# Inverse denominators of a linear attention: spread over partitions by DMA through DRAM and multiplied in by GpSimd

**Profile.** One profiled execution on the slowest core, in us unless ns is written; L12 is line 12 of the kernel. 1 busy time (PEld: TensorE's weight loads), 2 busy tenths in 40 slices (PEclk: granted clock), 3 DMA queues, 4 the chain that ended last, 5 costly groups with the idle time before them and its releaser, 6 DMA issues.

```text
span 7749.6 us, 147710 instructions
## 1 busy us (share of the span) xinstructions
PE 6952.8 (90%) x53876; PEld 3829.8 (49%) x53876; DVE 4854.1 (63%) x9455; ACT 3714.7 (48%) x6721; POOL 414.4 (5%) x164
## 2 busy tenths in 40 slices
PE   7998899998899998999988998889998899988897
PEld 4445555455454554544555544545455454544552
DVE  4666666656666666666666666666666666666665
ACT  4554444544445544455444454444554445544442
POOL 0000000000000000000000000000000000000000
PEclk9999999999999999999999999999999999999998
DMA  1000000000000000000000000000000000000000
GB/s 44 8 12 12 12 6 8 12 12 12 10 3 12 12 12 12 6 8 12 12 12 6 7 12 12 12 11 2 12 12 12 12 6 8 12 12 12 4 8 11
DMA packets 68401, 82.76 MB, mean 11 GB/s; under 512 B 13504, under 2 KB 66752, under 8 KB 67008
## 3 DMA queue, kind: packets, MB, share of 16 engines
q1 hardware_dynamic: 67520, 71.38, 3.5%
HBM read 19.94 MB, written 12.85 MB: 4 GB/s over the span
## 4 chain that ended last, share of the span: by engine, by line
PE 74%; DVE 13%; issue 6%; ACT 4%; SPq 1%; DMA 1%; DVEq 0%; ACTq 0%
PE lbank L587 40%; PE wbank L587 27%; PE wbank L697 5%; DVE lrs L1177 1%; DVE mx L1135 1%; SPq L563 1%; DMA xsb<-lxparts 1%; DVE qf L1234 1%; ACT qs L935 1%; PE wbank L725 1%; ACT lrs L972 1%; DVE qf L1224 1%; PE wbank L617 1%; ACT rs L928 0%; DVE vbd L1125 0%
## 5 line engine op out<-in xcount | busy, mean ns | idle before, releaser
L945 ACT ACTIVATE pts<-wbank 98x452 f32<-98x452 f32 x1024 | 556.7, 544 | 992.4 <-PE wbank L697 992.1
L587 PE MATMUL wbank<-kbd,qs 128*49 128x196 f32 x8192 | 931.8, 344 | 47.7 <-DVE pr L1137 47.7
L977 ACT ACTIVATE ex<-lbank,cst 112x512 f32<-112x512 f32 x896 | 586.6, 684 | 603.5 <-PE lbank L587 599.7
L1210 DVE SCALAR_TENSOR_TENSOR kf<-ex,lbank 112x512 f32<-112x512 f32 x896 | 592.0, 685 | 414.7 <-ACT ex L977 407.6
L1234 DVE TENSOR_TENSOR qf<-qf,lbank 128x392 f32<-128x392 f32 x1024 | 535.0, 558 | 444.7 <-PE lbank L587 435.6
L1135 DVE TENSOR_REDUCE mx<-wbank 113x8 f32<-113x392 f32 x1024 | 575.5, 562 | 289.4 <-PE wbank L587 262.9
L1026 POOL TENSOR_TENSOR kbd<-ks,cst 128x1568 f32<-128x1568 f32 x128 | 361.7, 2837 | 7053.8 <-DVE ks L1118 7053.8
L587 PEld LDWEIGHTS wbank<-kbd,qs 128*49 128x49 f32 x8192 | 488.1, 125 | 455.5 <-issue 260.4
L942 ACT ACTIVATE pr<-pr 113x392 f32<-113x392 f32 x1024 | 538.8, 526 | 350.4 <-DVE pr L1137 333.6
L984 ACT ACTIVATE ex<-lbank,cst 128x392 f32<-128x392 f32 x1024 | 552.2, 586 | 296.4 <-PE lbank L587 296.4
L1224 DVE SCALAR_TENSOR_TENSOR qf<-ex,lbank 128x392 f32<-128x392 f32 x1024 | 535.2, 559 | 227.3 <-ACT ex L984 227.3
(11 more groups left out here) (157 smaller groups left out, 10030.4 us busy)
## 6 DMA issues: line engine op xcount, KB each, us to landing
xsa<-lxparts SPq DMA_DIRECT2D x512, 49.0 KB, 1.9
xin<-x_dram SPq DMA_DIRECT2D x32, 392.0 KB, 3.9
xsb<-lxparts SPq DMA_DIRECT2D x256, 49.0 KB, 1.9
out_dram<-yo SPq DMA_DIRECT2D x32, 392.0 KB, 3.1
qf<-weights_dram SPq DMA_DIRECT2D x1, 1600.0 KB, 11.8
qf<-consts_dram SPq DMA_DIRECT2D x1, 1536.0 KB, 17.8
cst<-consts_dram SPq DMA_DIRECT2D x1, 1434.0 KB, 14.6
wts<-weights_dram SPq DMA_DIRECT2D x1, 1130.0 KB, 7.5
```

Source lines behind the costliest of these rows:

```text
L587: return nc.tensor.matmul(dst, lhsT, rhs, start=start, stop=stop)
L945: nc.scalar.activation(pts[:, u % 2, :, :], bank[0:2 * WTOK, :].rearrange("p (k q) -> p k q", k=4)[:, :, 0:PAIRQ], ACT.Copy)\
L977: nc.scalar.activation(ex[0:TILE, s[1] % 3, :], bank[0:TILE, :], ACT.Exp, bias=C("minus1", TILE)).then_inc(e_ready, 1)
L1210: V.scalar_tensor_tensor(out=kf[:, k % 4, :], in0=ex[0:TILE, k % 3, :], scalar=1.0, in1=lbank[lplace[("zk", k)][0]][0:TILE, :], op0=ALU.mi ...
```

**Timings so far.**

| | before |
|---|---|
| median of 3 runs | 7761.34 us (7752.24 to 7767.98) |
| span of the profiled execution | 7749.6 us |
| mean granted TensorE clock | 0.976 |
| busy PE (matmul) | 6952.8 us, 90% |
| busy DVE (VectorE) | 4854.1 us, 63% |
| busy ACT (ScalarE) | 3714.7 us, 48% |
| busy POOL (GpSimd) | 414.4 us, 5% |
| chain that ended last | PE 74%, DVE 13%, issue 6%, ACT 4%, DMA 1% |

**Task.**

```python
q = jax.nn.elu(x @ wq_w.T + wq_b) + 1.0            # (b, s, h, d)
k = jax.nn.elu(x @ wk_w.T + wk_b) + 1.0
q_cos, q_sin, k_cos, k_sin = (q * cos, q * sin, k * cos, k * sin)
kv_cos = jnp.einsum('bshx,bshz->bhxz', k_cos, v)
kv_sin = jnp.einsum('bshx,bshz->bhxz', k_sin, v)
qkv = jnp.einsum('bshx,bhxz->bshz', q_cos, kv_cos) + jnp.einsum('bshx,bhxz->bshz', q_sin, kv_sin)
denom = 1.0 / (jnp.einsum('bshd,bhd->bsh', q_cos, k_cos.sum(axis=1))
               + jnp.einsum('bshd,bhd->bsh', q_sin, k_sin.sum(axis=1)) + 1e-05)
o = qkv * denom[..., None]
```

**Patch.** The matrix `headsel`, the split into bf16 parts (`rparts`), the selection matmuls and VectorE's multiplies go. In their place SyncE stores the inverses of a half in a DRAM tensor `rows` with four DMAs (one for each group), waits for all four, and loads them back in eight rounds of four DMAs: each DMA repeats the rows of one head and two groups over 32 partitions. The loads go into `xg` (enlarged from 3 to 4 slices of 392 columns), used as two slots of two blocks; a slot is loaded again when GpSimd has multiplied both of its blocks. GpSimd then multiplies the 16 blocks of `qf` in place. ScalarE waits in the second half until the first half's blocks are multiplied before it writes `rd` again. The weight of a denominator step in the merging of the two parts is raised from 4 to 7, as much as the step that goes had. Left out below are the hunks that only move constants and drop the loading of `headsel`.

```diff
--- before.py
+++ after.py
@@ -92,6 +92,9 @@
     return c, early, late
 
 
+RSLOTS = 2
+
+
 def const_columns():
     c = Columns()
     for name in ("center", "centern", "mean", "ident"):
@@ -167,7 +170,7 @@
     steps.append(("state",))
     for j in range(2):
         steps += [("query", j, u) for u in range(BLOCKS + 2)]
-        steps += [("denom", j), ("rparts", j)]
+        steps.append(("denom", j))
         steps += [("spread", j, u) for u in range(BLOCKS + 2)]
         steps.append(("mix", j))
     steps += [("center", 1, j) for j in range(2)] + [("norm", 1, j) for j in range(2)] + [("scale", 1, j) for j in range(2)]
@@ -240,8 +243,6 @@
             f.append((3, ("ds", s[1])))
         elif s[0] == "spread":
             _, j, u = s
-            if u < BLOCKS:
-                f.append((u % 2, ("bc", j, u)))
             if u == GROUPS + 1:
                 f += [(2 + gp, ("y", j, gp)) for gp in range(2)]
         elif s[0] == "mix":
@@ -266,7 +267,7 @@
 WORK_W = {"load": 3, "center": 2, "norm": 2, "scale": 1, "qk": 2.14, "v": 2.14, "scores00": 4, "scores01": 4, "scores10": 5.6,
           "scores11": 4, "heads": 0.98, "proj": 2.8, "hidden": 8, "ffn": 2.55}
 WORK_L = {"center": 2, "norm": 1.68, "scale": 0.59, "parts": 2, "turn": 4, "key": 1.56, "state": 3.5, "query0": 1.2, "query1": 0.85,
-          "denom": 4, "rparts": 3, "spread0": 1, "spread1": 1, "mix": 4, "gate": 2.5, "expert0": 1, "expert1": 1, "out": 2, "store": 4.2}
+          "denom": 7, "spread0": 1, "spread1": 1, "mix": 4, "gate": 2.5, "expert0": 1, "expert1": 1, "out": 2, "store": 4.2}
 TABLES = ("center", "norm", "key", "query", "denom", "gate", "state", "store")
 
 
@@ -297,6 +298,7 @@
 
 
 def build(nc, x, weights, consts, out):
+    rows = nc.dram_tensor("inverses", (2, LHEADS, GROUPS, HALF), F32).ap()
     wplace, wfills = plan_banks(window_fills())
     lplace, lfills = plan_banks(linear_fills())
 
@@ -354,7 +356,6 @@
         xsa = sb("xsa", [128, GROUPS, QTOK], BF16)
         xsb = sb("xsb", [96, GROUPS, QTOK], BF16)
 
-        ra, rb = lxparts[:, 0, 0:HALF], lxparts[:, 1, 0:HALF]
         dt_, rd = lrs[:, 0, :], lrs[:, 1, :]
         yt = sb("yt", [128, 2, HALF])
         gl = sb("gl", [TILE, 4, KEYS * EXPERTS])
@@ -363,7 +364,8 @@
         gparts = sb("gparts", [TILE, TILES, PARTS, GROUPS * EXPERTS], BF16)
         gt = yt[0:GATE_ROWS, :, :].rearrange("p i n -> p (i n)")
         gtb = sb("gtb", [GATE_ROWS, QTOK], BF16)
-        xg = sb("xg", [128, 3, HALF])
+        xg = sb("xg", [128, 2 * RSLOTS, HALF])
+        spread = xg[:, :, :].rearrange("p (k i) n -> p k i n", i=2)
         yf = lxh
         yo = sb("yo", [TILE, GROUPS, TILES * CH])
 
@@ -408,7 +408,7 @@
         setup_step, bias_placed = sem("setup_step"), sem("bias_placed")
         split_step, split_ready = sem("split_step"), sem("split_ready")
         split_placed = [sem(f"split_placed{g}") for g in range(GROUPS)]
-        rsplit_step, rsplit_ready = sem("rsplit_step"), sem("rsplit_ready")
+        r_saved, r_spread = sem("r_saved"), [sem(f"r_spread{k}") for k in range(RSLOTS)]
         gate_step, gexp_ready, gates_ready, gt_ready = sem("gate_step"), sem("gexp_ready"), sem("gates_ready"), sem("gt_ready")
         xg_ready, y_ready, yo_ready = sem("xg_ready"), sem("y_ready"), sem("yo_ready")
 
@@ -453,7 +453,6 @@
                 l_read[("var", moe, j)] = (lln_ready, 4, 2 * moe + j)
             for u in range(BLOCKS):
                 l_read[("zq", j, u)] = (q_ready, 2 * BLOCKS, j * BLOCKS + u)
-                l_read[("bc", j, u)] = (qn_ready, 2 * BLOCKS, j * BLOCKS + u)
             l_read[("d", j)] = (dt_ready, 2, j)
             l_read[("ds", j)] = (lnd_ready, 2, j)
             for gp in range(2):
@@ -562,6 +561,22 @@
                         dst = xsa if to == "a" else xsb
                         sp.dma_start(dst[32 * slot:32 * slot + 32, g, :], lxparts[32 * g:32 * g + 32, part, :]).then_inc(split_placed[g], 16)
 
+            def spread_inverses(n):
+
+                for j in range(2):
+                    sp.wait_ge(r_ready, nth(n, 2, j))
+                    for g in range(GROUPS):
+                        sp.dma_start(rows[j, :, g, :], rd[32 * g:32 * g + LHEADS, :]).then_inc(r_saved, 16)
+                    sp.wait_ge(r_saved, 16 * GROUPS * (2 * n + j + 1))
+                    for k in range(BLOCKS // 2):
+                        c, half = k // 2, k % 2
+                        if k >= RSLOTS:
+                            sp.wait_ge(qn_ready, nth(n, 2 * BLOCKS, j * BLOCKS + 2 * (k - RSLOTS) + 1))
+                        for h in range(4):
+                            sp.dma_start(spread[32 * h:32 * h + 32, k % RSLOTS, :, :],
+                                         rows[j, 4 * c + h, 2 * half:2 * half + 2, :].unsqueeze(0).broadcast_to([32, 2, HALF]))\
+                                .then_inc(r_spread[k % RSLOTS], 16)
+
             def store(n):
                 sp.wait_ge(yo_ready, nth(n + 1, 2, 1))
                 sp.dma_start(out_tok[n], yo[:, :, :]).then_inc(stored, 16)
@@ -575,9 +590,11 @@
                 sp.wait_ge(xt_ready, nth(i, 1, 0))
                 sp.dma_start(xin[:, :, :], x_tok[i + 1]).then_inc(x_loaded, 16)
                 place_split(i - 1)
+                spread_inverses(i - 1)
                 store(i - 1)
             for m in range(IMAGES - 2, IMAGES):
                 place_split(m)
+                spread_inverses(m)
                 store(m)
             sp.wait_ge(stored, 16 * (IMAGES + 1))
 
@@ -833,14 +850,6 @@
                     mm(bank[:, 0:HALF], C("pairsum"), dt_).then_inc(l_fill(("ds", j)), 1)
                 elif kind == "spread":
                     _, j, u = s
-                    if u < BLOCKS:
-
-                        if u == 0:
-                            pe.wait_ge(rsplit_ready, nth(n, 2, j))
-                        bank = l_claim(pe, n, ("bc", j, u))
-                        select = headsel[:, u * 128:(u + 1) * 128]
-                        mm(bank[:, 0:HALF], select, ra, stop=False)
-                        mm(bank[:, 0:HALF], select, rb, start=False).then_inc(l_fill(("bc", j, u)), 1)
                     if u > GROUPS and u % GROUPS == 1:
                         c = u // GROUPS - 1
                         banks = [l_claim(pe, n, ("y", j, gp)) if c == 0 else lbank[lplace[("y", j, gp)][0]] for gp in range(2)]
@@ -986,6 +995,8 @@
                     j = s[1]
 
                     bank = l_filled(act, n, ("ds", j))
+                    if j == 1:
+                        act.wait_ge(qn_ready, nth(n, 2 * BLOCKS, BLOCKS - 1))
                     nc.scalar.activation(rd, bank[:, 0:HALF], ACT.Ln, bias=C("eps")).then_inc(lnd_ready, 1)
                     act.wait_ge(lnd_ready, nth(n, 2, j))
                     nc.scalar.activation(rd, rd, ACT.Exp, scale=-1.0).then_inc(r_ready, 1)
@@ -1028,7 +1039,12 @@
                                             C("headmask").unsqueeze(1).unsqueeze(3).broadcast_to(wide), ALU.mult).then_inc(kbd_ready, 1)
 
             def linear(n, s):
-                pass
+                if s[0] == "spread" and s[2] < BLOCKS:
+                    _, j, u = s
+                    k = u // 2
+                    if u % 2 == 0:
+                        pool.wait_ge(r_spread[k % RSLOTS], 64 * nth(n, BLOCKS // RSLOTS, j * BLOCKS // 2 // RSLOTS + k // RSLOTS))
+                    nc.gpsimd.tensor_tensor(qf[:, u, :], qf[:, u, :], spread[:, k % RSLOTS, u % 2, :], ALU.mult).then_inc(qn_ready, 1)
 
             run(pool, window, linear)
 
@@ -1179,19 +1194,6 @@
                     V.tensor_copy(middle, rest).then_inc(split_step, 1)
                     dve.wait_ge(split_step, nth(n, 6, 3 * j + 2))
                     V.tensor_tensor(low, rest, middle, ALU.subtract).then_inc(split_ready, 1)
-                elif kind == "rparts":
-
-                    j = s[1]
-                    dve.wait_ge(r_ready, nth(n, 2, j))
-                    V.tensor_scalar(ra, rd, C("second"), None, ALU.mult).then_inc(rsplit_step, 1)
-                    dve.wait_ge(rsplit_step, nth(n, 8, 4 * j))
-                    V.tensor_tensor(rd, rd, ra, ALU.subtract).then_inc(rsplit_step, 1)
-                    dve.wait_ge(rsplit_step, nth(n, 8, 4 * j + 1))
-                    V.tensor_copy(ra, rd).then_inc(rsplit_step, 1)
-                    dve.wait_ge(rsplit_step, nth(n, 8, 4 * j + 2))
-                    V.tensor_tensor(rd, rd, ra, ALU.subtract).then_inc(rsplit_step, 1)
-                    dve.wait_ge(rsplit_step, nth(n, 8, 4 * j + 3))
-                    V.tensor_scalar(rb, rd, C("second"), None, ALU.mult).then_inc(rsplit_ready, 1)
                 elif kind == "turn":
                     for half in range(2):
                         bank = l_filled(dve, n, ("turn", half))
@@ -1229,9 +1231,6 @@
                     V.tensor_tensor(dt_, bank[:, 0:HALF], C("cs")[:, j * HALF:(j + 1) * HALF], ALU.mult).then_inc(dt_ready, 1)
                 elif kind == "spread":
                     _, j, u = s
```

(14 more changed lines are left out.)

**Estimate beforehand.** TensorE was taken to bound the kernel, but a new DMA and GpSimd chain of 30.8 us a half against 23.5 and 21.5 would add 531 us over 32 images; less a little for cheaper issues, 8270 us, range 7980 to 8500.

**Outcome.** New time over old: 1.0799, so slower.

The changed kernel takes 8376.21 us (median of 4 executions, 8363.36 to 8389.41) against 7764.66 us for the kernel before, executed beside it: a ratio of 1.0799, 95% interval 1.0779 to 1.0819, so 8.0% slower. The profiled executions have spans of 8361.6 and 7749.6 us, 612 us apart.

A forecast was written before the change was run, and what follows sets the result against it.

The forecast's parts named there:

- TensorE bounds the stage before, and work taken from it saves at most some 450 us: Spreading stage: TensorE is the bound; dropping 64 selection matmuls an image (447.0 us busy) alone saves at most about 450 us.
- A half's chain takes 30.8 us against 23.5 and 21.5: Stores, loads and GpSimd multiplies take 30.8 us a half, adding 16.6 us an image, 531 us over 32.
- The start, from the inverses to the first multiply: Head of a half's chain: four stores 3.7 us, then a slot's four loads 4.3 us.
- The issue of a DMA: SyncE's cost for each store or load: 2.42/4 = 0.6 us.
- The landing of 98 KB: Each of a slot's four loads: 2.5 us, estimated from 1.9 us for a 49 KB DMA.
- A multiply of GpSimd: One block of 392 columns: 0.71 us, from 2.84 us for 1568; about 1.5 us for a slot's two blocks.
- a slot's round: Loads of 4.3 us plus two multiplies of about 1.5 us: 5.8 us, four times a half, 23.2 us.
- The forecast time: Whole changed kernel: 8270 us, range 7980 to 8500, with chance 0.90 of being slower.
- what was taken off for cheaper issues: Whole time: a little subtracted from the summed loss because DMA issues may be cheaper, giving 8270 us.
- The rest of the kernel stays as it is: Outside the spreading stage: no loss put down; the forecast counted only the halves' chains, 531 us over 32 images.
- The way to the other side: cheap issues and freely overlapping loads: Spreading stage: half-cost issues, overlapping loads of two slots, chain about 17 us, time about 7450 us; chance of faster 0.08.

**Why the kernel became slower, and where the prediction was right and wrong.**

**Main cause.** The kernel became 8.0% slower (7764.66 to 8376.21 us) because the spread inverses reach the blocks through a serial chain that TensorE, working in program order, can't get past: stores, their landing, the first loads (6.9 us in the half that was followed, from the end of the inversion at 4144.96 to the first multiply at 4151.82), and then four rounds of a slot at 5.7 us each, in which a load waits for the multiplies and the multiplies for the load. With stores and loads left out (each block multiplied by the unspread inverses) the kernel took 7424.93 us (one execution), so the DMA path is worth 951 us, the clock's part included. With a third slot added and all else the same it took 7925.14 us (one execution): the wait for a slot was 451 us of that. Most of the 500 us that are left is the late start: from the end of the inversion to the first multiply the 64 halves took 462 us with three slots (458 with two) and 5 us without DMAs.

**TensorE bounds the stage before, and work taken from it saves at most some 450 us.** Right in direction. With stores and loads left out the kernel was 340 us faster than before; the removed matmuls had been busy 447.0 us, and for 65.1 us TensorE had waited for the split inverses. In the changed kernel none of it shows, as TensorE waits 684.7 us for the multiplied blocks.

**A half's chain takes 30.8 us against 23.5 and 21.5.** Right in sum: 29.8 and 31.4 us as medians (22.9 and 21.6 before), +543 us over the images where +531 were forecast. The mechanism was right too: a late first load, then the turn of a slot. That the sum comes this close is luck in part, as its terms were off in both directions:

- The start, from the inverses to the first multiply, was put at 8.0 us (3.7 for the stores, 4.3 for a slot's first loads). It measured 6.6 and 7.7 us as medians of the first and second halves.
- The issue of a DMA was put at 0.6 us, from copies within SBUF. The loads from DRAM have a median of 421 ns, and the first of four 0.30 us, so four take 1.2 to 1.3 us, where 1.8 were put down ahead of the landing.
- The landing of 98 KB was put at 2.5 us; it measured 2.3. The Trainium skill, page "DMA: Bandwidth & Descriptors", section "Anatomy of one DMA — SWDGE (gpsimd) path", gives, for DMAs that GpSimd issues, a fixed part of about 2.0 us that goes mostly into the receipt of the last write. The DMAs here are issued by SyncE; their rows agree that most of the time doesn't grow with the bytes, but the small ones lie below that figure: 24.5, 49 and 98 KB landed after 1.6, 1.9 and 2.3 us, so four times the bytes cost 0.7 us. No run here shows where the fixed part goes.
- A multiply of GpSimd was put at 0.71 us, by columns from one of 1568 columns that takes 2.84 us. It measured 1.01 us. This term was too low by 0.3 us x 16 = 4.8 us of work a half, or 2 x 0.3 = 0.6 us in each round of a slot, which the cheaper issues gave back. The larger operation repeats both its operands along some dimension, the new one reads two full tiles; no run tells whether that is the reason. The Trainium skill, page "GPSIMD Engine Reference", section "3.1 Elementwise — side-by-side cycle accounting", gives about 2.6 cycles an element for two inputs and calls this the limit of the read port; at its 1.2 GHz that is an estimate of 0.85 us for 392 columns before any fixed cost, nearer to the 1.01 us than the scaled row was. For 1568 columns the same figure gives an estimate of 3.40 us, and there the measured 2.84 us decides.

So a slot's round, forecast at 5.8 us, came out at 5.7 us by terms that cancelled. The forecast time lay 106 us under the measured one, of which about 69 us stem from the next step, 12 from the stages (543 for 531) and some 25 from what was taken off for cheaper issues: the issues were cheaper, but GpSimd used that up.

**The rest of the kernel stays as it is.** This was assumed, and 69 us were missed; nothing was put down for the clock either, inside the stages or outside. TensorE waited 7.4 us at one go in the second half of the image that was followed, its granted clock fell from 1.00 to between 0.53 and 0.70, at times the lower of its levels (1.2 GHz), and the eight `ms` matmuls took 2.88 us for 1.54. The stretch of 10 us after the stage, 93% busy, was granted 0.53. The Trainium skill, page "TensorE: Matmul & The Clock Gate", section "The HAM clock gate (the "warmup" mystery)", says that a gate halves the clock after idleness; by that rule a TensorE kept busy should run faster with more work, and the run with idle time filled agrees: with 4096 matmuls added that nobody reads the kernel took 8283.42 us, 93 us less, at a mean granted clock of 0.965 for 0.92. The clock is also most of why TensorE's busy time did not fall although 447 us of matmuls had gone: with stores and loads left out, at a clock of 0.976, the same 51828 matmuls were busy for 359 us less. Those 93 us are about a seventh of the 612. Of the 82 us between the profiled executions 70 lie within the stages and 13 in the rest, so of the 69 us missed there the clock explains 13, and what made the others stays open. As the clock did not come back quite to the 0.976 of before and the added work may itself delay something, its full share stays open too.

**The way to the other side: cheap issues and freely overlapping loads.** The condition was partly met (issues of 0.42 us) and did not suffice, because two slots allow no more overlap. With three slots the loads did overlap (163 GB/s in the stage, 127 with two), GpSimd's multiplies stood nearly back to back, and still the kernel took 7925.14 us, over the 7764.59 of before. The stages there took 24.5 and 24.4 us, against 22.9 and 21.6 before, as medians. From the first multiply to the last they were shorter than before (16.7 and 15.7 us, 18.8 and 16.4 before); it is the start that was longer (6.7 and 7.8 us, 3.1 and 4.2 before). So with enough slots the late start alone, some 228 us over the program, is more than the 161 us that this kernel lost. The price put on this way held as well: 7450 us were forecast for a chain of 17 us, and with stores and loads left out the stages took 18.8 and 16.7 us and the kernel 7424.93.

**Which engine multiplies is the smaller question.** With VectorE making the multiplies (0.56 us each) out of two slots the kernel took 8160.34 us, 216 us less; out of three slots 7851.63 us, ratio 1.0105 (1.0081 to 1.0128). There SyncE's 32 issues, 16.0 us a half, take over as the pace, and TensorE waits 125.2 us for VectorE in the window part, 23.8 with GpSimd multiplying. The start is as late there as in the other kernels with DMAs: 459 us over the 64 halves for 234 before, 225 us more, where the kernel as a whole lost 79 us (7851.63 against 7772.19 for the kernel before, executed beside it).

**What to carry to other kernels.**

When work moves from an engine to a DMA path, price the new chain by its latency and its buffers, not by busy time: with s slots the pace of a round is (issues + landing + use) / s, here (1.3 + 2.4 + 2.0) / 2 = 2.9 us for 2.0 us of multiplies, until the issues or the use alone take longer, as with three slots. One slot more was worth 451 of 951 us. What it can't give back is the start, from the last result to the first use; other work of the waiting engine put there, or an earlier start of the chain, should help, but no run here tried either. A gap costs more than its own length where the clock falls with it: filling the gaps with idle matmuls gave 93 us back. Removed work counts only if nothing slower takes its place on the path.

**What the runs showed of the hardware.**

- A load that repeats rows over partitions depends on how it is cut. Four DMAs of 98 KB, each from one row group, landed after 2.3 us; the same 392 KB as one DMA with a source of four row groups landed after 6.5 to 8.8 us in the image that was followed, at 73 GB/s and with the 16 DMA engines busy 0.24 of the time in a stretch of 20 us, while the x load of 392 KB landed after 4.3 us in the same kernel. The kernel with it took 9478.52 us, 1102 us more than with four. The Trainium skill, page "DMA: Bandwidth & Descriptors", section "Why a DMA increments its semaphore by 16 and not by 1", says that the number of DMA engines is the largest up to 16 that divides the slowest dimension of both sides; for a slowest dimension of 4 that makes 4 of 16, and the share of 0.24 agrees.
- GpSimd's cost of a column is not one number: a multiply of 1568 columns took 2.84 us, one of 392 columns 1.01 us. The two differ in how they read their operands as well.
- TensorE was busy for 0.63 us of 8 and its granted clock was 0.70 in that stretch; in a stretch of 10 us behind the stage, 93% busy, it was still 0.53, near the lower of its levels (1.2 GHz).
